# A small vision tower on eight cores: which half of a product is copied out of PSUM first, and which engine splits two weight matrices when

## The chip, the cores and the metric

The program runs on all 8 cores of one Trainium2 chip, one image on each core, with no exchange between them. The metric is the device time of the slowest core in microseconds (us).

## The reference

Each image of 3 x 128 x 128 is cut into 64 patches. With two class rows that makes S = 66 rows of D = 192. After an embedding and a small attention with complex scores, four transformer layers follow. Layers 1 and 3 have eight experts beside the dense feed-forward block; each row uses the two experts with the largest gate values. Cut to what matters here:

```python
for i in range(4):
    nx = t5_layer_norm(h, ln1[i])
    q, k, v = (nx @ w for w in (attn_q[i], attn_k[i], attn_v[i]))     # 12 heads of 64
    attn = softmax(q @ k.T + bias)
    h = h + (attn @ v) @ attn_o[i]
    nx = t5_layer_norm(h, ln2[i])
    y = relu(nx @ ffn_wi[i]) @ ffn_wo[i]
    if i in (1, 3):
        logits = nx @ gate_w                          # 8 experts
        vals, idx = top_k(logits, 2)
        cw = weights of the two experts, softmax(vals)
        y += sum(cw[:, e] * (gelu(nx @ w1[e]) @ w2[e]) for e in range(8))
    h = h + y
```

## The kernel before

Every weight matrix is one slot of 128 x 1152 fp32 in SBUF. To keep accuracy TensorE multiplies with a high and a low part of each: ScalarE writes the high part (`split[:, 0]`, a copy in the type fp32r, line 747), and VectorE or GpSimd then subtracts it from the raw matrix to get the low part (`split[:, 1]`, `low_parts`, line 281). The 52 matrices that are split so are numbered in the order of their use (`SPLITS`): 0 to 4 are layer 0, 5 to 25 layer 1, 26 to 30 layer 2, 31 to 51 layer 3. `LOW_BY_POOL` says once and for all which of them GpSimd does; in this text P15 is GpSimd's subtraction of matrix 15 and D16 VectorE's of matrix 16. From 15 to 26 and from 40 to 51 the odd ones are GpSimd's and the even ones VectorE's. P15 and P41 are the matrices of expert 5's first product (layer 1 and layer 3), D16 and D40 those of the second products of experts 2 and 1.

Nothing is scheduled by a planner: each engine has its own list of instructions, written by hand, and semaphores order them. Where in its list an engine makes which subtractions is set by tables of limits: `POOL_LOWS[layer]` (GpSimd: behind the first and the second inverse root of a layer), `DVE_LOWS[layer]` (VectorE: ahead of the feed-forward blocks), `HIGHS[layer]` (ScalarE), and `ahead(layer, e)` inside the blocks of an expert layer. A limit is the number of the first matrix that isn't done yet; each engine goes on from where it stopped.

SyncE loads the raw matrices in order into eight slots. The load of matrix m waits until the low part of m - 8 is done (line 324), and a load that waits holds up all those behind it.

The attention of a layer ends in two halves of six heads. For half 0, TensorE transposes the probabilities, then `inverse_sums_spread(0)` writes the inverse sums of the softmax, spread over the rows of each head, into PSUM (`scores(0)[:, 1]`), then `context(0)` writes the product with v into the other bank (`scores(0)[:, 0]`), then `context(1)` and `inverse_sums_spread(1)` do the same for half 1. `scores(0)` is the pair of banks `sc` of the profile, `scores(1)` is `big` 0 and 1. ScalarE copies the context out of PSUM into `ctxT` (line 747), VectorE multiplies `ctxT` by the spread rows, which it reads out of PSUM (line 1050), and `out_products` (o_raw, line 405) multiply with the output matrix.

An expert layer goes on so: the row sum goes to GpSimd, which takes the inverse root (lines 349 and 350). VectorE waits for it and does the subtraction that `DVE_LOWS` gives it (D16 or D40). It then scales the gate values (line 1066) and half of the dense block's hidden rows (line 1068), and finds the two largest gate values (`two_largest`, lines 941 to 944): line 942 subtracts the largest from the second, 66 x 1. ScalarE takes the exponential of that (line 871), then loads the table for GELU and makes the hidden rows of expert 1 (line 866). VectorE works out the weights of the experts (`expert_weights`, lines 949 to 954) and sets `cw_ready`. GpSimd makes no subtraction between its root and `cw_ready`; P15 and P41 come behind that.

The nine blocks (dense, then eight experts) then follow in TensorE's order `block_order`: first products of block e + 2, second products of block e - 1, and between them the transposes of the hidden rows (`turn(e)`, line 468). `turn(e)` waits until VectorE has read the transposes of block e - 1 out of PSUM: two casts to the high part (line 1078) and two subtractions to the low part (line 931). Behind these, VectorE adds block e - 2 to the row (lines 965 and 966) and makes the subtractions up to `ahead(layer, e)`; that is 16 in block 0 and 18 in block 1 of layer 1, and 42 in block 0 of layer 3.

Of the kernel before, what the change touches and what calls it, by code (L numbers as in the profile page):

```python
# [7 lines left out]
ALU = mybir.AluOpType  # L8
# [9 lines left out]
S, PATCHES, CLS = 66, 64, 2  # L18
# [5 lines left out]
KT = F // 128  # L24
# [6 lines left out]
HP = HG // 2  # L31
# [55 lines left out]

LOW_BY_POOL = {m for m in range(len(SPLITS)) if 3 <= m < 16 or 27 < m < 40 or m % 2 and m > 14}

POOL_LOWS = ((8, 10), (15, 15), (33, 35), (40, 40))  # L90
DVE_LOWS = (0, 17, 28, 41)
HIGHS = ((7, 8, 10, 11, 13), (14, 15, 17, 18), (32, 33, 35, 36, 37), (38, 39, 41, 42))
LAST_LOWS, LAST_HIGHS = (29, len(SPLITS)), (32, len(SPLITS))

# [12 lines left out]
def vit_tower(nc, weights, patches, tok_w, rows, wcomplex, buckets, features, out):  # L107
    with ExitStack() as ctx:
        def sb(name, shape, dt=F32):
            return ctx.enter_context(nc.sbuf_tensor(name, shape, dt))  # L110

        def sem(name):
            return ctx.enter_context(nc.semaphore(name))
# [53 lines left out]
        ctxT = sb("ctxT", [128, KT, S])  # L167
# [9 lines left out]
        def bank(name):  # L177
# [26 lines left out]
        bias_full, emb_full, xt_full, c_full, qT_full, kT_full, s_full, pT_full, ctx_full, spread_full, cctx_full = (  # L204
            sem(n) for n in ("bias_full", "emb_full", "xt_full", "c_full", "qT_full", "kT_full", "s_full", "pT_full",
                             "ctx_full", "spread_full", "cctx_full"))
# [5 lines left out]
        qa_ready, ka_ready, v_ready, qT_ready, kTa_ready, pT_ready, ctxa_ready = (  # L212
            sem(n) for n in ("qa_ready", "ka_ready", "v_ready", "qT_ready", "kTa_ready", "pT_ready", "ctxa_ready"))
# [4 lines left out]
        xd_ready, qd_ready, kd_ready, kTd_ready, mag_ready, sub_ready, vd_ready, sums_ready, ctxd_ready = (  # L218
            sem(n) for n in ("xd_ready", "qd_ready", "kd_ready", "kTd_ready", "mag_ready", "sub_ready", "vd_ready", "sums_ready",
                             "ctxd_ready"))  # L220
# [5 lines left out]
        def ln_no(layer, which):  # L226

            return 1 + 2 * layer + which - 1
# [37 lines left out]
        def low_by(m):  # L266

            return int(m in LOW_BY_POOL)
# [5 lines left out]
        def low_parts(engine, wait_on, parity, at, upto):  # L274

            upto = min(upto, len(SPLITS))
            for m in range(at, upto):
                if low_by(m) == parity:
                    wait_on.wait_ge(hi_ready, m + 1)
                    w = split[m % SPLIT_SLOTS]  # L280
                    engine.tensor_tensor(w[:, 1, :], raw[m % RAW_SLOTS][:, 0:SLOT], w[:, 0, :].bitcast(F32),  # L281
                                         ALU.subtract).then_inc(lo_ready[parity], 1)
            return max(at, upto)

        def scores(half):

            return (sc01, big01)[half]
# [53 lines left out]
        def _(pool):  # L341
# [42 lines left out]
            for layer in range(LAYERS):  # L384
                for which in (1, 2):
                    k = ln_no(layer, which)
                    if k > 1:
                        pool.wait_ge(ms_ready, k - 1)
                        inverse_root(rstd[:, k:k + 1], ms[:, k:k + 1], EPS_RMS).then_inc(rstd_ready, 1)
                    split_at = low_parts(nc.gpsimd, pool, 1, split_at, POOL_LOWS[layer][which - 1])  # L390
                if layer in MOE_LAYERS:
# [351 lines left out]
        def _(act):  # L743
            hid_no = Tally()

            def copy(dst, src):
                return nc.scalar.activation(dst, src, ACT.Copy)  # L747
# [44 lines left out]
            split_at = high_parts(0, 1)  # L792
# [9 lines left out]
            split_at = high_parts(split_at, 2)  # L802
# [12 lines left out]
            split_at = high_parts(split_at, 3)  # L815
# [3 lines left out]
            split_at = high_parts(split_at, 6)  # L819

            for layer in range(LAYERS):
                k = ln_no(layer, 1)
                x_main(k)
                if layer:
                    mean_square(k)
                else:
                    act.wait_ge(rstd_ready, 2)
                    act.wait_ge(xt_full, 4)
                    scaled(h[:, :], h[:, :], rstd_ln[:, 1:2]).then_inc(h_scaled, 1)
                if layer - 1 in MOE_LAYERS:  # L830
                    table_of(ACT.Exp)
                split_at = high_parts(split_at, HIGHS[layer][0])

                act.wait_ge(rstd_ready, k + 2)
                for half in range(2):
                    act.wait_ge(proj_full["k"], 2 * layer + half + 1)
                    scaled(tok["k"][:, half * HALF:(half + 1) * HALF], big[1 + 2 * half][0:S, 0:HALF], rstd[:, k:k + 1]).then_inc(ka_ready, 1)
                    act.wait_ge(qT_full, 2 * layer + half + 2)
                    copy(qkT[:, half].rearrange("p x j n -> p (x j n)"), tp[half][:, 0:KT * S]).then_inc(qT_ready, 1)
                    split_at = high_parts(split_at, HIGHS[layer][1])  # L840
                for half in range(2):
                    act.wait_ge(low_full, 2 * layer + half + 1)
                    nc.scalar.activation(prob[:, half].rearrange("p (b j) n -> p b (j n)", b=2), scores(half)[0:S, :, 0:HP * S], ACT.Exp).then_inc(exp_ready, 1)
                    if half == 0:
                        transposed_probs(2 * (layer + 1), 0)
                act.wait_ge(proj_full["v"], 2 * layer + 2)
                scaled(tok["v"][:, HALF:2 * HALF], big[3][0:S, 0:HALF], rstd[:, k:k + 1]).then_inc(v_ready, 1)
                transposed_probs(2 * (layer + 1), 1)
                for half in range(2):
                    act.wait_ge(ctx_full, 2 * layer + half + 1)  # L850
                    copy(ctxT[:, half * HP:(half + 1) * HP, :], scores(half)[:, 0, 0:HP * S].rearrange("p (j n) -> p j n", j=HP)).then_inc(ctxa_ready, 1)
                split_at = high_parts(split_at, HIGHS[layer][2])

                k = ln_no(layer, 2)
                x_main(k)
                mean_square(k)
                split_at = high_parts(split_at, HIGHS[layer][3])
                act.wait_ge(rstd_ready, k + 2)
                for e in range(blocks_of(layer)):
                    n = ffn_no(layer, e)  # L860
                    if n >= 2:

                        act.wait_ge(hT_full, 2 * (n - 1))
                    for b in range(2 if e else 1):
                        act.wait_ge(hid_full, 2 * n + b + 1)
                        nc.scalar.activation(hid[n % 2][:, b * HALF:(b + 1) * HALF], hid_banks(e)[b][0:S, 0:HALF],  # L866
                                             ACT.Gelu if e else ACT.Relu, scale=rstd[:, k:k + 1]).then_inc(hid_a_ready, 1)
                    if layer in MOE_LAYERS and e == 0:

                        act.wait_ge(diff_ready, MOE_LAYERS.index(layer) + 1)  # L870
                        nc.scalar.activation(gsc[:, 1:2], gsc[:, 0:1], ACT.Exp).then_inc(ediff_ready, 1)
                    if layer not in MOE_LAYERS:
                        for part in range(2):
                            act.wait_ge(hT_full, 2 * n + part + 1)
                            copy(hidT_hi[n % 2][:, part * KT // 2:(part + 1) * KT // 2, :],
                                 tp[part][:, 0:KT // 2 * S].rearrange("p (j n) -> p j n", j=KT // 2)).then_inc(hTa_ready, 1)
                    if layer not in MOE_LAYERS:
                        split_at = high_parts(split_at, HIGHS[layer][4])
                    elif e != blocks_of(layer) - 2:
                        split_at = high_parts(split_at, min(ahead(layer, e), LAST_HIGHS[MOE_LAYERS.index(layer)]))  # L880
# [6 lines left out]
        def _(dve):  # L887
# [110 lines left out]
            split_at = low_parts(nc.vector, dve, 0, 0, 1)  # L998
# [13 lines left out]
            split_at = low_parts(nc.vector, dve, 0, split_at, 3)  # L1012
# [13 lines left out]
            for layer in range(LAYERS):  # L1026
# [17 lines left out]
                        nc.vector.tensor_scalar(tok["v"][:, 0:HALF], big[2][0:S, 0:HALF], rstd[:, k:k + 1], None, ALU.mult).then_inc(vd_ready, 1)  # L1044
                for half in range(2):

                    dve.wait_ge(spread_full, 2 * layer + half + 1)
                    dve.wait_ge(ctxa_ready, 2 * layer + half + 1)
                    part = ctxT[:, half * HP:(half + 1) * HP, :].rearrange("p j n -> p (j n)")
                    nc.vector.tensor_tensor(part, part, scores(half)[:, 1, 0:HP * S], ALU.mult).then_inc(ctxd_ready, 1)  # L1050
                dve.wait_ge(o_full, layer + 1)
                dve.wait_ge(h_scaled, 1)

# [3 lines left out]
                k = ln_no(layer, 2)  # L1057
                x_tail(k)
                dve.wait_ge(rstd_ready, k + 2)
                split_at = low_parts(nc.vector, dve, 0, split_at, DVE_LOWS[layer])  # L1060
                for e in range(blocks_of(layer)):
                    n = ffn_no(layer, e)
                    if e == 0:
# [31 lines left out]
                    if layer in MOE_LAYERS and e < blocks_of(layer) - 2:  # L1095
                        split_at = low_parts(nc.vector, dve, 0, split_at, ahead(layer, e))
# [100 lines left out]
```

## Time and the profile before

| | us |
|---|---|
| median of 3 runs | 189.1 (189.07 to 189.67) |
| profiled execution | 189.24 |
| its span, slowest core (cores 0 and 7) | 187.7 |
| its span, fastest core (core 6) | 184.4 |
| around the span, 189.24 - 187.70 | 1.54 |

Busy time of core 0: PE (TensorE matmul) 173.0 us, DVE (VectorE) 102.7, ACT (ScalarE) 115.0, POOL (GpSimd) 121.2. All rows are of core 0 where nothing else is said.

How to read the rows: in the timeline a row has the start in us from the span's start, the length in us, the engine, the line of the kernel, the operation, output and inputs, shapes and count; neighbours of one kind are merged. In brackets stands the idle time of the engine ahead of the row and what ended it. PEld is TensorE's weight load, which stands ahead of each matmul. In the chain, "issue" is time in which the engine waited for nothing that the profile shows.

### The profile page before, as it was taken

Reading aid. Unit: us, or ns where it says so; the run is one execution under the profiler, and the core shown is the slowest. Engines: PE = TensorE matmul, PEld = TensorE weight load, DVE = VectorE, ACT = ScalarE, POOL = GpSimd, SP = SyncE. Lnnn points to the kernel's source line nnn. Section 1 sums busy time; section 2 is a strip of 40 time slices with the busy share of each in tenths; the row PEclk is TensorE's granted clock in tenths of the full one; section 3 lists DMA queues with packets and bytes.
Section 4 is the critical chain, followed back from the end, with each engine's and each line's share of the span. In section 5 each row is a group of like instructions: output and inputs, shape, how many; then the busy total and the mean of one; then the engine's idle time right before and its main releaser. Section 6 shows DMA issues by size and latency. Waiting matters only on the chain.

```text
span 187.7 us, 4799 instructions; the slowest of 8 cores (184.4 to 187.7 us)
## 1 busy us (share of the span) xinstructions
PE 173.0 (92%) x1563; PEld 120.2 (64%) x1563; DVE 102.7 (55%) x252; ACT 115.0 (61%) x188; POOL 121.2 (65%) x82
## 2 busy tenths in 40 slices
PE   5799999999989998999999799988999899999991
PEld 2435453577566775678888667756577567788890
DVE  1046775335242446758779733532335479999562
ACT  3017974467676584898777446675467679993200
POOL 4010032699698992099999639919897708999701
PEclk9999996999999999999999999999999999999998
DMA  6894999997835576019999993660747660830000
GB/s 103 211 302 145 207 302 314 329 283 228 252 99 180 157 232 241 7 24 335 302 318 351 321 339 116 192 229 9 232 146 231 165 235 7 258 123 0 3 0 11
DMA packets 9979, 35.36 MB, mean 188 GB/s; under 512 B 1973, under 2 KB 2595, under 8 KB 9957
## 3 DMA queue, kind: packets, MB, share of 16 engines
q1 hardware_dynamic: 9957, 35.07, 60.5%
q8 instruction: 13, 0.21, 0.5%
q14 instruction: 9, 0.07, 0.2%
HBM read 35.01 MB, written 0.06 MB: 187 GB/s over the span
## 4 chain that ended last, share of the span: by engine, by line
PE 79%; issue 6%; ACT 4%; DVE 4%; DMA 3%; SPq 1%; POOLq 0%; DVEq 0%; ACTq 0%
PE big L405 56%; PE sc L405 13%; PE tp L468 7%; DMA rows_sb<-rows 3%; PE tp L473 2%; ACT split L747 1%; ACT xT_hi L750 1%; PE tp L461 1%; DVE mag L1002 1%; SPq L307 1%; PE tp L463 1%; DVE h_pad L1054 0%; PE tp L405 0%; ACT L773 0%; ACT hidT_hi L747 0%
## 5 line engine op out<-in xcount | busy, mean ns | idle before, releaser
L281 POOL TENSOR_TENSOR split<-raw,split 128x1152 fp32r<-128x1152 f32 x27 | 80.2, 2992 | 7.7 <-ACT split L747 6.4
L747 ACT ACTIVATE split<-raw 128x1152 fp32r<-128x1152 f32 x40 | 45.4, 1161 | 6.0 <-DMA raw<-weights 6.0
L405 PE MATMUL big<-split,xT_hi 128*66 128x384 f32 (+1 forms) x192 | 35.0, 352 | 1.1 <-ACT xT_hi L750 0.5
L281 DVE TENSOR_TENSOR split<-raw,split 128x1152 fp32r<-128x1152 f32 x13 | 24.6, 1895 | 3.8 <-POOL rstd L350 2.0
L405 PE MATMUL big<-split,hidT_hi 128*66 128x192 f32 x240 | 25.5, 255 | 0.8 <-ACT hidT_hi L747 0.8
L405 PEld LDWEIGHTS big<-split,hidT_hi 128*66 128x66 f32 x240 | 21.7, 137 | 5.0 <-issue 4.8
L405 PEld LDWEIGHTS big<-split,xT_hi 128*66 128x66 f32 (+1 forms) x192 | 15.9, 135 | 13.3 <-issue 10.9
L405 PE MATMUL big<-warm 128*128 128x512 bf16 x74 | 21.7, 435 | 1.9 <-DVE warm L981 1.9
L281 POOL TENSOR_TENSOR split<-wc_sb,split 128x1152 fp32r<-128x1152 f32 x6 | 18.2, 3028 | 7.5 <-DVE cw L954 6.3
L405 PE MATMUL big<-split,xT_lo 128*66 128x384 f32 (+1 forms) x96 | 20.7, 338 | 0.0
L1078 DVE CAST hidT_hi<-tp 128x198 fp32r<-128x198 f32 x36 | 11.3, 356 | 8.8 <-PE tp L468 8.4
L866 ACT ACTIVATE hid<-big,rstd 66x384 f32<-66x384 f32 x20 | 10.6, 573 | 7.7 <-PE big L405 7.6
L405 PEld LDWEIGHTS big<-warm 128*128 128x128 bf16 x74 | 7.4, 111 | 10.8 <-issue 7.0
L405 PE MATMUL big<-split,hidT_lo 128*66 128x192 f32 x120 | 13.9, 251 | 0.0
L931 DVE TENSOR_TENSOR hidT_lo<-tp,hidT_hi 128x198 fp32r<-128x198 f32 x40 | 12.5, 353 | 1.9 <-ACT hidT_hi L747 1.9
L468 PE MATMUL tp<-ident,hid 66*128 66x66 f32 x120 | 11.3, 228 | 1.7 <-DVE hidT_lo L931 1.4
L468 PEld LDWEIGHTS tp<-ident,hid 66*128 66x128 f32 x120 | 9.6, 142 | 4.2 <-issue 4.0
L1034 DVE TENSOR_SCALAR q_tok<-big,rstd 66x384 f32<-66x384 f32 x8 | 4.9, 614 | 13.1 <-PE big L405 13.1
L405 PE MATMUL sc<-split,xT_hi 128*66 128x384 f32 (+1 forms) x64 | 11.7, 352 | 0.0
L405 PEld LDWEIGHTS big<-split,hidT_lo 128*66 128x66 f32 x120 | 11.6, 137 | 0.0
L405 PEld LDWEIGHTS big<-split,xT_lo 128*66 128x66 f32 (+1 forms) x96 | 9.2, 135 | 2.5
L281 POOL TENSOR_TENSOR split<-tokw,split 128x1152 fp32r<-128x1152 f32 x4 | 10.5, 2634 | 0.0
(160 smaller groups left out, 256.7 us busy)
## 6 DMA issues: line engine op xcount, KB each, us to landing
raw<-weights SPq DMA_DIRECT2D x40, 576.0 KB, 6.6
tokw<-weights SPq DMA_DIRECT2D x6, 576.0 KB, 5.0
wc_sb<-weights SPq DMA_DIRECT2D x6, 576.0 KB, 5.6
o_raw<-weights SPq DMA_DIRECT2D x4, 576.0 KB, 9.3
wc_sb<-wcomplex SPq DMA_DIRECT2D x1, 768.0 KB, 7.6
tokw<-tok_w SPq DMA_DIRECT2D x3, 192.0 KB, 5.2
bias<-bias_rows SPq DMA_DIRECT2D x1, 204.2 KB
patch_sb<-patches SPq DMA_DIRECT2D x1, 198.0 KB, 2.7
```

Source lines behind the costliest of these rows:

```text
L281: engine.tensor_tensor(w[:, 1, :], raw[m % RAW_SLOTS][:, 0:SLOT], w[:, 0, :].bitcast(F32), ALU.subtract).then_inc(lo_ready[parity], 1)
L307: sp.dma_start(tokw_sb[:, ks, :], tok_w[:, ks, :]).then_inc(in_tok[part], 16)
L405: return nc.tensor.matmul(out_ap, lhsT, rhs, start=first, stop=last, **kw)
L461: nc.tensor.transpose(tp[0][:, 0:S], src[:, 0:HEAD], ident[0:S, 0:S]).then_inc(xt_full, 1)
L463: nc.tensor.transpose(tp[1][:, 0:S], src[:, HEAD:], ident[0:S, 0:S]).then_inc(xt_full, 1)
L468: last = nc.tensor.transpose(bank_ap[:, n * S:(n + 1) * S], src[:, j * 128:(j + 1) * 128], ident[0:S, 0:S])
L473: last = nc.tensor.transpose(tp[g][0:S, j * S:(j + 1) * S], prob[:, g, j, :], ident[0:S, 0:S])
L747: return nc.scalar.activation(dst, src, ACT.Copy)
L866: nc.scalar.activation(hid[n % 2][:, b * HALF:(b + 1) * HALF], hid_banks(e)[b][0:S, 0:HALF], ACT.Gelu if e else ACT.Relu, scale=rstd[:, k: ...
L931: return nc.vector.tensor_tensor(dst, whole, hi.bitcast(F32), ALU.subtract)
L1034: nc.vector.tensor_scalar(tok["q"][:, half * HALF:(half + 1) * HALF], big[2 * half][0:S, 0:HALF], rstd[:, k:k + 1], None, ALU.mult).then_i ...
L1078: nc.vector.tensor_copy(hi[:, part_of[part], :], tiles(tp[part])).then_inc(hTd_ready, 1)
```

## The change

- In all four layers the two inputs of half 0 change places. ScalarE waits for the spread rows instead of the context and copies those into `ctxT`; VectorE waits for the context instead of the spread rows and multiplies it out of PSUM. Half 1 stays as it was, and TensorE's order too.
- `DVE_LOWS` and the call that used it go. Only D16 and D40 were made there; they move to the next place where VectorE makes subtractions, D16 behind block 1 of layer 1 and D40 behind block 0 of layer 3 (behind the experts' weights).
- `POOL_LOWS` of layers 1 and 3 goes up from 15 to 16 and from 40 to 42 behind the second root, so that P15 and P41 come straight behind the root, ahead of the wait for `cw_ready`.

```diff
-POOL_LOWS = ((8, 10), (15, 15), (33, 35), (40, 40))
-DVE_LOWS = (0, 17, 28, 41)
+POOL_LOWS = ((8, 10), (15, 16), (33, 35), (40, 42))
...
-                for half in range(2):
-                    act.wait_ge(ctx_full, 2 * layer + half + 1)
-                    copy(ctxT[:, half * HP:(half + 1) * HP, :], scores(half)[:, 0, 0:HP * S].rearrange("p (j n) -> p j n", j=HP)).then_inc(ctxa_ready, 1)
+                act.wait_ge(spread_full, 2 * layer + 1)
+                copy(ctxT[:, 0:HP, :], scores(0)[:, 1, 0:HP * S].rearrange("p (j n) -> p j n", j=HP)).then_inc(ctxa_ready, 1)
+                act.wait_ge(ctx_full, 2 * layer + 2)
+                copy(ctxT[:, HP:KT, :], scores(1)[:, 0, 0:HP * S].rearrange("p (j n) -> p j n", j=HP)).then_inc(ctxa_ready, 1)
...
-                    dve.wait_ge(spread_full, 2 * layer + half + 1)
+                    dve.wait_ge(spread_full if half else ctx_full, 2 * layer + half + 1)
                     dve.wait_ge(ctxa_ready, 2 * layer + half + 1)
                     part = ctxT[:, half * HP:(half + 1) * HP, :].rearrange("p j n -> p (j n)")
-                    nc.vector.tensor_tensor(part, part, scores(half)[:, 1, 0:HP * S], ALU.mult).then_inc(ctxd_ready, 1)
+                    nc.vector.tensor_tensor(part, part, scores(half)[:, half, 0:HP * S], ALU.mult).then_inc(ctxd_ready, 1)
...
                 x_tail(k)
                 dve.wait_ge(rstd_ready, k + 2)
-                split_at = low_parts(nc.vector, dve, 0, split_at, DVE_LOWS[layer])
                 for e in range(blocks_of(layer)):
```

## Rows read from the trace of the kernel before

**Rows 1.** The page, part 4: the chain that ended last, by engine.

```profile
PE 79%; issue 6%; ACT 4%; DVE 4%; DMA 3%; SPq 1%; POOLq 0%; DVEq 0%; ACTq 0%
```

**Rows 2.** The list of cores: span and mean granted clock of TensorE.

```profile
core 0: 187.7 us, clock 0.987
...
core 3: 187.6 us, clock 0.982
```

**Rows 3.** Timeline of core 0 by engine, end of layer 1.

```profile
99.73 3.90 DVE L281 TENSOR_TENSOR split<-raw,split 128x1152 fp32r<-128x1152 f32 x1 [0.17 <-DVE h_pad L966]
99.73 2.68 POOL L281 TENSOR_TENSOR split<-raw,split 128x1152 fp32r<-128x1152 f32 x1
104.97 0.56 PE L468 MATMUL tp<-ident,hid 66*128 66x66 f32 x6 [1.39 <-DVE hidT_lo L931]
```

**Rows 4.** Timeline of core 3 by engine, the same place.

```profile
101.00 1.36 DVE L281 TENSOR_TENSOR split<-raw,split 128x1152 fp32r<-128x1152 f32 x1 [0.17 <-DVE h_pad L966]
102.19 0.70 PE L405 MATMUL big<-split,hidT_lo 128*66 128x192 f32 x6
102.73 0.54 PE L468 MATMUL tp<-ident,hid 66*128 66x66 f32 x6
```

**Rows 5.** Windows, cores 0, 3: length; busy (count) PE, PEld, DVE, ACT, POOL; clock; DMA; GB/s.

```profile
28.00:36.00 8.00, 7.36 (x33) 3.40 (x33) 4.06 (x13) 4.04 (x5) 2.78 (x7) 0.79 0.99 322
...
28.00:36.00 8.00, 7.38 (x23) 3.26 (x24) 3.43 (x12) 3.11 (x5) 2.17 (x6) 0.57 1.00 323
```

**Rows 6.** Timeline of core 0, end of the attention of layer 1.

```profile
66.28 0.57 PE L405 MATMUL sc<-ident,rc 66*64 66x66 f32 x12
66.45 0.50 ACT L747 ACTIVATE probT<-tp 66x396 f32<-66x396 f32 x1
66.68 0.52 PE L405 MATMUL sc<-probT,v_tok 66*64 66x66 f32 x12
67.03 0.19 DVE L936 RECIPROCAL rc<-rc 66x6 f32<-66x6 f32 x1
67.31 0.34 ACT L747 ACTIVATE ctxT<-sc 128x198 f32<-128x198 f32 x1 [0.36 <-PE sc L405]
67.75 0.36 DVE L1050 TENSOR_TENSOR ctxT<-ctxT,sc 128x198 f32<-128x198 f32 x1 [0.53 <-ACT ctxT L747]
68.23 1.82 PEld L405 LDWEIGHTS big<-o_raw,ctxT 128*66 128x66 f32 x12 [0.24 <-issue]
68.31 0.36 DVE L1050 TENSOR_TENSOR ctxT<-ctxT,big 128x198 f32<-128x198 f32 x1 [0.20 <-ACT ctxT L747]
```

**Rows 7.** Timeline of core 0, the weight loads of layer 0's output products.

```profile
46.02 1.82 PEld L405 LDWEIGHTS big<-o_raw,ctxT 128*66 128x66 f32 x12 [0.16 <-issue]
```

**Rows 8.** Timeline of core 0, from the second root of layer 1.

```profile
72.53 0.56 POOL L350 TENSOR_TENSOR rstd<-rstd,exponent 66x1 f32<-66x1 f32 x1
73.27 1.36 DVE L281 TENSOR_TENSOR split<-raw,split 128x1152 fp32r<-128x1152 f32 x1 [1.02 <-POOL rstd L350]
75.47 0.16 DVE L942 TENSOR_TENSOR gsc<-top 66x1 f32<-66x1 f32 x1
78.08 0.75 PE L468 MATMUL tp<-ident,hid 66*128 66x66 f32 x6
79.36 2.68 POOL L281 TENSOR_TENSOR split<-wc_sb,split 128x1152 fp32r<-128x1152 f32 x1 [6.26 <-DVE cw L954]
```

**Rows 9.** Timeline of core 0 by engine, the same place of layer 3.

```profile
148.06 1.15 ACT L747 ACTIVATE split<-raw 128x1152 fp32r<-128x1152 f32 x1
151.62 0.16 DVE L942 TENSOR_TENSOR gsc<-top 66x1 f32<-66x1 f32 x1
155.60 0.63 DVE L1078 CAST hidT_hi<-tp 128x198 fp32r<-128x198 f32 x2 [0.17 <-DVE cw L954]
156.70 2.83 DVE L281 TENSOR_TENSOR split<-raw,split 128x1152 fp32r<-128x1152 f32 x1
158.31 0.54 PE L468 MATMUL tp<-ident,hid 66*128 66x66 f32 x6
```

## The prediction, made before the changed kernel ran

> **What bounds the kernel now.** I read the chain of waits first. TensorE holds 79% of it [rows 1], so a change gains only where TensorE stands still, or where a chain of small steps on other engines feeds it. Next I took the list of cores: the time is that of the slowest, and two very different cores share that place, core 0 with 187.7 us and core 3 with 187.6 [rows 2]. The timeline tells why.
>
> On core 0, at the end of layer 1, VectorE's subtraction D26 and GpSimd's P27 start in the same instant, 99.73. P27 takes 2.68 and D26 3.90, so VectorE stood until GpSimd was through and then needed 1.22 more. Its casts for block 7 came that much later, and TensorE's last turn waits 1.39 us for VectorE [rows 3]. On core 3 VectorE was first: D26 takes 1.36, and the turn begins at 102.73, 0.16 before the modelled end of the products ahead of it (102.19 + 0.70) [rows 4]. The lost race costs core 0 thus 1.39 + 0.16 = 1.55 us. Core 3 is as slow for another reason: from 28 to 36 us its granted clock is 0.57 of full speed, on core 0 it is 0.79 [rows 5]. Both are mixtures of the upper level (2.4 GHz) and the lower (1.2 GHz). TensorE is busy 7.4 of the 8 us on both, so the work that core 3 gets done there is less by up to (0.79 - 0.57) x 8 = 1.8 us at full clock. Nothing of the change runs before 40 us; this loss stays, on whichever core it falls.
>
> The other places of interest are the gap ahead of the output products [rows 6, 7] and the opening of the two expert layers [rows 8, 9].
>
> **Half 0 of the context, four layers.** Now ScalarE copies the context from 67.31 to 67.65, VectorE multiplies from 67.75 to 68.11, and TensorE's weight loads for the output products start at 68.23 after 0.24 idle [rows 6]. After the change ScalarE needs the spread rows, done at 66.28 + 0.57 = 66.85, but is busy with the transposed probabilities until 66.95; its copy of 0.34 ends at 67.29. The context is done at 66.68 + 0.52 = 67.20 and VectorE's reciprocal at 67.22, so the copy is last: with the same 0.10 from copy to multiply VectorE runs from 67.39 to 67.75, and with the same 0.12 to the loads TensorE may go on at 67.87. It is free at 68.23 - 0.24 = 67.99 [rows 6]. The gap closes with 0.12 to spare. The second half is not moved: its multiply ends at 68.31 + 0.36 = 68.67, and the seventh load, half of 1.82 behind 67.99, comes at 68.90. Counts and lengths of instructions stay the same. Gain: 0.24 in layers 1 to 3, whose rows are alike, and 0.16 in layer 0 [rows 7], 3 x 0.24 + 0.16 = 0.88 us. If the cover of 0.12 is gone, the gain shrinks by what is lacking; bounds 0 and 0.88, and I take 0.88.
>
> **The race at the end of layer 1.** P15 leaves the place behind the experts' weights, where it ran 2.68 from 79.36 [rows 8], so GpSimd is one subtraction further on in the blocks, while VectorE gets D16 in addition behind block 1. There P17 is running (from 79.36, until 82.04); D16 waits for its end, P19 then waits for D16, and the two engines alternate from there. VectorE's own work between two subtractions is at least the casts and low parts, 1.10 (155.60 to 156.70 [rows 9]), and the addition of a block on top. It asks some 1.1 to 1.8 us into a P of 2.68, and waits 0.9 to 1.6 each time; neither a simultaneous start nor a whole lost P is in reach. The delay of its casts lies beside a turn that comes later. So the 1.55 go on a core that loses the race now, and nothing on one that wins it. I keep 0.05 for a late turn: 1.50. Bounds 0 and 1.55.
>
> **P15 and P41 beside the routing.** GpSimd's root ends at 72.53 + 0.56 = 73.09, and P15, whose high part is long done, follows at once: 73.09 + 2.68 = 75.77. VectorE loses D16 there (73.27, 1.36 [rows 8]) and reaches the gate values sooner. But line 942, the subtraction of the two largest, reads two SBUF tensors. It now runs from 75.47 to 75.63 [rows 8]. Whether an operation of 66 x 1 waits for a P that is running is not in the trace. The nearest row with two SBUF inputs is D26: it waited for all of P27 [rows 3]; so did D42 for the rest of P41 (2.83 against 1.36 [rows 9, 4]). The nearest row with one such input is a reciprocal of 0.19 in the middle of GpSimd's P13, not slowed [rows 6]. Line 942 is the first kind, so I let it wait: it ends 0.14 to 0.30 later than now in layer 1 (75.77, plus at most its own 0.16); I take 0.2. In layer 3 P41 waits for its high part, 148.06 + 1.15 = 149.21, some 0.15 more for the signal, and ends at 152.04, against 151.62 + 0.16 = 151.78 now [rows 9]: 0.26 to 0.42 later, I take 0.3. Behind line 942 wait ScalarE's exponential, the GELU table, the hidden rows of block 1 and TensorE's turn(1), which even now takes 0.75 [rows 8] where a turn without a wait takes 0.54 [rows 9]. So it all reaches the end: +0.5 us, bounds -0.42 (no wait, and both stalls of 0.21 go) and +0.72.
>
> The Trainium skill speaks against this part: "SBUF — State Buffer", section "SBUF: two separate sides", says that VectorE and GpSimd share a port pair as an exclusive lock, which a VectorE operation with two SBUF inputs has to win from a GpSimd operation that reads SBUF, for the whole instruction. The 3.90 of D26 agrees, its 2.68 + 1.22 being the whole of P27 and the rest of its own; no run here shows it for a tiny operation. By that rule the forecast below stands; without it the first rival holds.
>
> **D40 in the blocks of layer 3, and SyncE's loads.** D40 now follows the experts' weights, where the casts of block 1 begin at 155.60; with 1.36 more these end 1.36 later. Casts and low parts end at 155.60 + 1.36 + 1.10 = 158.06, and some 0.25 for the signal makes 158.31, which is just when turn(2) begins [rows 9] (both move alike with line 942). From there VectorE and GpSimd alternate as in layer 1. Cost 0 to 0.4, I take 0.1. Load 23 waits for P15 and goes 6.3 us sooner (82.04 to 75.77); load 24 waits for D16 and goes at 83.3 instead of 82.04, where load 23 held it; load 48 waits for D40 and goes later by as much as D40 moves, from behind the root to 155.60, some six us, and load 49 behind it is now held by load 48 instead of P41. ScalarE copies 24 and 48 blocks later, so I cost these at nothing; if load 24 is not covered, it costs at most its 1.2.
>
> **The sum.** Core 0: 187.70 - 0.88 - 1.50 + 0.5 + 0.1 = 185.92. With 1.54 around the span 187.46; the profiled execution is 0.14 above the median, so 187.3 us.
>
> **Rivals.**
> (a) A core with core 3's clock sets the time. It has no race to win back: 187.6 - 0.88 + 0.6 = 187.3, as a median 188.7. For it: the profiled execution has such a core. Against: had one of these also lost the race, the time would have been 1.5 above 189.2, and the three runs go to 189.67 only.
> (b) Line 942 does not wait. Then -0.42 in place of +0.5: 186.4.
> (c) The output products wait for something else, and the change does not close the gap it aims at: 187.3 + 0.88 = 188.2. Against: the 0.12 to spare.
> (d) Slower: in layer 3 P43 takes the port ahead of D40. Then VectorE waits 2.68 more with the casts of block 1 behind it, turn(2) is late by all of that since nothing covers it: 190.0. It decides itself by whether the high part of matrix 43 is there when the experts' weights are done. ScalarE makes it behind the hidden rows of block 1 and a copy of 1.15, so D40 should be about 1 us ahead.
>
> **How the numbers follow.** Forecast 187.3 with 0.42; (a) 0.25; (b) 0.2; (c) 0.07; (d) 0.06. The range goes from just under (b) to just over (a): 186.1 to 189.0. A measurement can tell about 0.3% from no change here, that is 188.5 and 189.7. The forecast, (b), (c) and a few of (a)'s executions are below: 0.73; most of (a) lies within: 0.21; (d) above: 0.06.
>
> **What would show it.** In the changed kernel's profile: no idle ahead of the output products' weight loads; at the end of layer 1 no VectorE subtraction of 3.9 and no idle of 1.39 ahead of a turn, on any core; line 942 longer than 0.16 in both expert layers, ending as P15 and P41 end, and turn(1) longer than 0.75; in layer 3 every D from 42 on with a wait of about 1 us, and turn(2) without idle. If line 942 stays at 0.16, (b) is right; if a D of over 3.5 us turns up anywhere, the alternation failed; if the slowest core is one with a clock of about 0.6 between 28 and 36 us, it is (a).

## The result and the profile after

The changed kernel takes 187.57 us (median of 13 runs, 185.73 to 188.87), the kernel before beside it 189.31 (13 runs, 188.84 to 190.72). The ratio is 0.989, with a 95% interval of 0.9866 to 0.9914; the medians differ by 1.74 us. Three of the 13 executions of the changed kernel lie more than 1.5% above its fastest and count as slow: the ratio leaves them out, and the median of the other ten is 187.4. The profiled execution took 187.54, and its slowest core is core 3 with 185.97 us.

The chain of waits by engine (the page's part 4) and the list of cores of the changed kernel. TensorE's share of the chain rose from the 79% of [rows 1]; the slowest core has a granted clock of 0.991, against 0.987 and 0.982 for the two of [rows 2].

```profile
PE 81%; issue 5%; ACT 4%; DMA 3%; DVE 3%; SPq 1%; POOLq 0%; DVEq 0%; ACTq 0%
```

```profile
core 0: 184.0 us, clock 1.000
core 1: 185.9 us, clock 0.991
...
core 3: 186.0 us, clock 0.991
```

Core 3 of the changed kernel may be laid beside core 0 of the kernel before, because their clocks agree in the stretch that differs most between cores. The windows from 28 to 36 us, core 3 first and then core 0, answer to [rows 5]: core 3 now has the 0.79 that core 0 had there, core 0 has the full clock.

```profile
28.00:36.00 8.00, 7.36 (x33) 3.44 (x33) 4.06 (x13) 4.04 (x5) 2.79 (x7) 0.79 1.00 332
...
28.00:36.00 8.00, 7.65 (x47) 4.17 (x49) 4.26 (x14) 5.03 (x7) 3.60 (x7) 1.00 1.01 330
```

Lines 281, 405, 468 and 747 of the kernel before are 280, 404, 467 and 746 in the changed one; in the experiments some numbers shift by one in the same way.

The stages of these two cores follow. Each length is the difference of two starts in the timelines: TensorE's first output product of a layer's attention (named O0 to O3) and VectorE's first scaling of q in a layer (Q1 to Q3). Before, O1 to Q2 on core 0 is 68.26 to 112.45; after, on core 3, 67.93 to 110.64. The stages of a column add up to its span within 0.02.

| stage | before, core 0 | after, core 3 | difference |
|---|---|---|---|
| start to O0 (holds half 0 of layer 0) | 46.05 | 45.90 | -0.15 |
| O0 to Q1 | 12.45 | 12.49 | +0.04 |
| Q1 to O1 (attention of layer 1) | 9.76 | 9.54 | -0.22 |
| O1 to Q2 (experts of layer 1) | 44.19 | 42.71 | -1.48 |
| Q2 to O2 | 9.76 | 9.55 | -0.21 |
| O2 to Q3 | 12.44 | 12.50 | +0.06 |
| Q3 to O3 | 9.76 | 9.69 | -0.07 |
| O3 to the end (experts of layer 3) | 43.29 | 43.61 | +0.32 |
| span | 187.70 | 185.97 | -1.73 |

Almost all of it lies in one stage. Before, five cores needed 44.09 to 44.19 us from O1 to Q2 and three (3, 4 and 6) 42.53 to 42.55; after, all eight need 42.65 to 42.73.

Timeline of core 3 by engine, end of the attention of layer 1, in answer to [rows 6]:

```profile
66.83 0.34 ACT L746 ACTIVATE ctxT<-sc 128x198 f32<-128x198 f32 x1
67.27 0.36 DVE L1050 TENSOR_TENSOR ctxT<-ctxT,sc 128x198 f32<-128x198 f32 x1 [0.17 <-ACT ctxT L746]
67.45 0.55 PE L404 MATMUL big<-ident,rc 66*64 66x66 f32 x12
67.92 1.82 PEld L404 LDWEIGHTS big<-o_raw,ctxT 128*66 128x66 f32 x12
68.18 0.36 DVE L1050 TENSOR_TENSOR ctxT<-ctxT,big 128x198 f32<-128x198 f32 x1 [0.55 <-ACT ctxT L746]
```

The weight loads have no idle ahead of them any more. Half 0 is finished at 67.27 + 0.36 = 67.63, 0.29 before the loads begin. The second half is done at 68.54, before the seventh load (67.92 + 0.91 = 68.83).

The same core at the second root of layer 1, in answer to [rows 8]:

```profile
72.76 2.65 POOL L280 TENSOR_TENSOR split<-wc_sb,split 128x1152 fp32r<-128x1152 f32 x1
74.85 0.58 DVE L942 TENSOR_TENSOR gsc<-top 66x1 f32<-66x1 f32 x1
75.52 0.20 ACT L871 ACTIVATE gsc<-gsc 66x1 f32<-66x1 f32 x1 [1.43 <-DVE gsc L942]
75.74 1.28 ACT L866 ACT_TABLE_LOAD   x1
77.78 0.82 PE L467 MATMUL tp<-ident,hid 66*128 66x66 f32 x6
79.91 2.83 DVE L280 TENSOR_TENSOR split<-raw,split 128x1152 fp32r<-128x1152 f32 x1
```

P15 ends at 75.41 and line 942, begun at 74.85, at 75.43: it takes 0.58 instead of 0.16. Behind it come the exponential, the table load and turn(1), which takes 0.82 instead of 0.75. The last row is D16, in its new place in the blocks.

The opening of layer 3, in answer to [rows 9], shows the same, with line 942 ending at 150.03 and P41 at 150.01. D40 (153.75) comes before P43 (154.93) and takes 1.36, so it does not wait; turn(2) at 156.55 has no idle ahead of it.

```profile
147.34 2.67 POOL L280 TENSOR_TENSOR split<-raw,split 128x1152 fp32r<-128x1152 f32 x1
149.31 0.72 DVE L942 TENSOR_TENSOR gsc<-top 66x1 f32<-66x1 f32 x1
152.35 0.84 PE L467 MATMUL tp<-ident,hid 66*128 66x66 f32 x6
153.75 1.36 DVE L280 TENSOR_TENSOR split<-raw,split 128x1152 fp32r<-128x1152 f32 x1 [0.17 <-ACT split L746]
154.93 2.73 POOL L280 TENSOR_TENSOR split<-raw,split 128x1152 fp32r<-128x1152 f32 x1 [4.92 <-ACT split L746]
156.12 2.75 DVE L280 TENSOR_TENSOR split<-raw,split 128x1152 fp32r<-128x1152 f32 x1
156.55 0.54 PE L467 MATMUL tp<-ident,hid 66*128 66x66 f32 x6
```

The end of layer 1, in answer to [rows 3, 4]:

```profile
99.50 2.01 DVE L280 TENSOR_TENSOR split<-raw,split 128x1152 fp32r<-128x1152 f32 x1 [0.17 <-DVE h_pad L966]
103.19 0.54 PE L467 MATMUL tp<-ident,hid 66*128 66x66 f32 x6
```

D26 now takes 2.01 to 2.08 on every core, where it took 3.90 or 1.36, and no core has an idle of 1.39 ahead of the turn.

### The profile page after: what moved, and what is told of

Read it like the earlier page. It is cut to its first block, busy times and chain, and to the rows that moved or that the text cites. A ratio compares the mean times of both kernels' runs of the same rounds, so it can differ in the third digit from the quotient of the medians.

```text
span 185.9 us, 4799 instructions; the slowest of 8 cores (184.0 to 186.0 us)
## 1 busy us (share of the span) xinstructions
PE 172.7 (93%) x1563; PEld 120.0 (65%) x1563; DVE 105.7 (57%) x252; ACT 115.2 (62%) x188; POOL 119.9 (64%) x82
## 4 chain that ended last, share of the span: by engine, by line
PE 81%; issue 5%; ACT 4%; DMA 3%; DVE 3%; SPq 1%; POOLq 0%; DVEq 0%; ACTq 0%
PE big L404 57%; PE sc L404 13%; PE tp L467 7%; DMA rows_sb<-rows 3%; PE tp L472 2%; ACT split L746 1%; PE tp L460 1%; DVE mag L1002 1%; SPq L306 1%; ACT xT_hi L749 1%; PE tp L462 1%; DVE h_pad L1054 0%; PE tp L404 0%; ACT L772 0%; ACT hidT_hi L746 0%
## 5 line engine op out<-in xcount | busy, mean ns | idle before, releaser
L280 POOL TENSOR_TENSOR split<-raw,split 128x1152 fp32r<-128x1152 f32 x27 | 78.8, 2938 | 11.7 <-ACT split L746 6.9
L280 DVE TENSOR_TENSOR split<-raw,split 128x1152 fp32r<-128x1152 f32 x13 | 26.3, 2020 | 1.9 <-DVE h_pad L966 0.9
L866 ACT ACTIVATE hid<-sc,rstd 66x384 f32<-66x384 f32 x16 | 8.4, 576 | 3.9 <-PE sc L404 3.9
```

## The experiments

My theory going in: the race is worth 1.5 us, half 0 some 0.9, and the wait of line 942 costs about 0.5. The rival: the routing step costs nothing that reaches the end, or the gain is half 0's and the race a property of single executions. Medians are of the slowest core, whose clock varies from execution to execution; so beside each ratio I give the stage lengths, which, lost races aside, agree within some 0.15 us from core to core.

**Half 0 alone.** The two tables and the call of VectorE's subtractions stay as before.

```diff
-POOL_LOWS = ((8, 10), (15, 16), (33, 35), (40, 42))
+POOL_LOWS = ((8, 10), (15, 15), (33, 35), (40, 40))
+DVE_LOWS = (0, 17, 28, 41)
...
                 dve.wait_ge(rstd_ready, k + 2)
+                split_at = low_parts(nc.vector, dve, 0, split_at, DVE_LOWS[layer])
```

> Only the change of half 0: spread rows copied, context multiplied out of PSUM; D16, D40, P15 and P41 stay where they were. Theory: the idle ahead of the output products' weight loads (0.24, in layer 0 0.16) goes, so that the stretch from a layer's first query scaling to its output products is 0.2 us shorter in each layer; the race at the end of layer 1 stays, with D26 of 3.9 us on some cores and 1.36 on others. Layers 1 and 3 keep their turn(1) of 0.75. Time about 0.6 us under before (ratio 0.997). Rival: the race hangs on so little that the half alone decides it, then D26 is the same on all cores, and the time is 2 us lower (all win) or does not move (all lose).

189.02 us, against 189.13 for the kernel before on the same chip: ratio 0.9986 (0.9953 to 1.0019), not to be told from no change; the 0.997 expected lies within the interval too. The stages show that half 0 does its part: Q1 to O1 and Q2 to O2 are 9.54 to 9.60 on all cores against 9.76. But O1 to Q2 is 44.11 to 44.21 on seven cores and 42.55 on one: the race is still there. Core 0, end of layer 1, in the timeline:

```profile
98.28 3.90 DVE L281 TENSOR_TENSOR split<-raw,split 128x1152 fp32r<-128x1152 f32 x1 [0.17 <-DVE h_pad L967]
103.53 0.56 PE L468 MATMUL tp<-ident,hid 66*128 66x66 f32 x6 [1.37 <-DVE hidT_lo L932]
```

On core 6 the lost race is one subtraction earlier, at D24, and D26 then waits for a part only:

```profile
93.89 3.90 DVE L281 TENSOR_TENSOR split<-raw,split 128x1152 fp32r<-128x1152 f32 x1 [0.17 <-DVE h_pad L967]
...
99.37 2.17 DVE L281 TENSOR_TENSOR split<-raw,split 128x1152 fp32r<-128x1152 f32 x1 [0.17 <-DVE h_pad L967]
```

Half 0 alone also gives something back in layer 3: O3 to the end is 43.43 to 43.53, against 43.27 to 43.40 before. Core 0 there:

```profile
144.10 2.63 POOL L281 TENSOR_TENSOR split<-wc_sb,split 128x1152 fp32r<-128x1152 f32 x1 [1.34 <-ACT split L747]
146.81 0.22 POOL L349 TENSOR_SCALAR rstd<-ms 66x1 f32<-66x1 f32 x1
...
147.92 1.36 DVE L281 TENSOR_TENSOR split<-raw,split 128x1152 fp32r<-128x1152 f32 x1 [1.15 <-POOL rstd L350]
...
152.60 0.84 PE L468 MATMUL tp<-ident,hid 66*128 66x66 f32 x6
```

The squares for the root are summed at 146.34 + 0.19 = 146.53, but GpSimd is in a subtraction until 146.73, so the root starts 0.28 behind the squares. In the kernel before that distance was 0.16 (148.32 behind 148.16). D40 and the routing behind it are thus 0.13 later, and turn(1) takes 0.84 for 0.76.

**The moves alone.** The kernel before with the new tables and without the call; half 0 stays as it was.

```diff
-POOL_LOWS = ((8, 10), (15, 15), (33, 35), (40, 40))
-DVE_LOWS = (0, 17, 28, 41)
+POOL_LOWS = ((8, 10), (15, 16), (33, 35), (40, 42))
...
-                split_at = low_parts(nc.vector, dve, 0, split_at, DVE_LOWS[layer])
```

> Only the moves of the subtractions: P15 and P41 behind the root, D16 and D40 in the blocks; half 0 as before. Theory: no core loses a race, every D from 16 on waits about 1 us for the P that is running, no idle of 1.39 ahead of a turn; line 942 takes 0.6 and 0.73 instead of 0.16. Layer 1 gains 1.45 on a core that lost the race and loses 0.1 on one that won it, layer 3 loses 0.25. The idle of 0.24 ahead of the output products stays. Time 1.0 us under before (ratio 0.994 to 0.995). Rival: the half was needed too for the alternation, then a D of over 3.5 us stays.

187.76 us, ratio 0.9928 (0.9895 to 0.996). O1 to Q2 is 42.61 to 42.71 on all eight cores, O3 to the end 43.52 to 43.59, and the attention stages of layers 1 and 2 stay at 9.76; that of layer 3 is 9.89 to 9.91 on all eight, where before five cores had 9.76 and three 9.91. So the moves alone bring nearly the whole gain, and the race is the reason: 44.15 - 42.66 = 1.49 on a core that lost it.

**The race won by other means.** The kernel before, and in block 6 of layer 1 the subtraction goes ahead of the addition of the block, so that VectorE asks about 0.6 us earlier. Nothing else changes.

```diff
+                    if (layer, e) == (1, 6):
+                        split_at = low_parts(nc.vector, dve, 0, split_at, ahead(layer, e))
                     if e >= 2:
...
```

> The kernel before, with one instruction moved: in block 6 of layer 1 VectorE makes D26 ahead of adding block 4 instead of behind it, half a us sooner. Theory (the race costs 1.55 us): D26 starts ahead of P27 on all cores, takes 1.36 to 2.0 and no turn waits for it; the stretch from layer 1's output products to layer 2's first query scaling is 42.5 us on all cores instead of 42.5 on some and 44.1 on others. Time 0.9 to 1.5 us under before (ratio 0.992 to 0.995), as another slow core may then set it. Rival: D26 is not what the turn waits for; then the idle ahead of it stays on some cores and the time does not move.

187.93 us, ratio 0.9935 (0.9908 to 0.9962); O1 to Q2 is 42.52 to 42.59 on all cores. Core 0:

```profile
96.40 1.84 DVE L281 TENSOR_TENSOR split<-raw,split 128x1152 fp32r<-128x1152 f32 x1
98.16 0.40 DVE L966 SCALAR_TENSOR_TENSOR h_pad<-big,cw,h_pad 66x192 f32<-66x192 f32 x1
```

D26 begins 3.27 behind D24 (93.13) here, and 3.85 in the kernel before (99.73 - 95.88): 0.58 earlier, by the length of the addition and the idle behind it. It takes 1.81 to 1.88, that is 1.36 and a wait for P25, and no core loses. Three earlier subtractions of VectorE in the kernel before, core 0, show how the race comes about:

```profile
84.25 1.65 DVE L281 TENSOR_TENSOR split<-raw,split 128x1152 fp32r<-128x1152 f32 x1 [0.17 <-DVE h_pad L965]
...
92.03 1.38 DVE L281 TENSOR_TENSOR split<-tokw,split 128x1152 fp32r<-128x1152 f32 x1 [0.17 <-DVE h_pad L966]
...
95.88 1.36 DVE L281 TENSOR_TENSOR split<-raw,split 128x1152 fp32r<-128x1152 f32 x1 [0.17 <-DVE h_pad L966]
```

Each waits for GpSimd less than the one before it: 0.29 for D18, 0.02 for D22, nothing for D24. VectorE asks a little later each time, until D26 begins together with P27. The tie is the end of a slow drift.

This run prices the race by itself: 44.15 - 42.55 = 1.6 us of a stage. It also shows that no step of the change is needed for that part: two lines in one block do it.

**Both subtractions behind the root.** The changed kernel with VectorE's call kept, so that D16 and D40 meet a running P15 and P41.

```diff
+DVE_LOWS = (0, 17, 28, 41)
...
                 dve.wait_ge(rstd_ready, k + 2)
+                split_at = low_parts(nc.vector, dve, 0, split_at, DVE_LOWS[layer])
```

> The whole change, but VectorE keeps D16 and D40 ahead of the gate values, as before: P15 and D16 then stand side by side behind the root, and so do P41 and D40. Theory (of two subtractions at once the second waits for all of the first): D16 takes 3.7 to 3.9 instead of 1.36, line 942 and turn(1) come 2.2 to 2.5 us later than in the kernel before; in layer 3 either D40 waits like that or P41 waits and then line 942 for its end, 1.8 to 2.5. Against the change 4 us more, 191.5 us, slower than before (ratio 1.01 to 1.015). Rival: the two engines only share the port's bandwidth, then both subtractions lengthen by some tenths and the time stays near the change's.

193.31 us, ratio 1.022 (1.0192 to 1.0249), more than I had expected. Core 0, second root of layer 1:

```profile
70.10 2.66 POOL L281 TENSOR_TENSOR split<-wc_sb,split 128x1152 fp32r<-128x1152 f32 x1
70.30 3.67 DVE L281 TENSOR_TENSOR split<-raw,split 128x1152 fp32r<-128x1152 f32 x1 [1.02 <-POOL rstd L350]
74.82 0.16 DVE L943 TENSOR_TENSOR gsc<-top 66x1 f32<-66x1 f32 x1
```

D16 waits until P15 ends at 72.76 and is through at 73.97. Line 942 ends 4.88 behind the start of P15 (74.98 - 70.10), in the changed kernel 2.67 (75.43 - 72.76): 2.2 later. D40 does the same (3.69). The stages lose 2.2 (layer 1, 44.85 to 44.93 on seven cores; the eighth, which is the slowest, has 46.10 and a D20 of 3.85, a lost race of its own) and 3.0 (layer 3, 46.55 to 46.65) against the changed kernel. The further 0.8 of layer 3 goes with other late subtractions there: D42 takes 3.75 to 3.84 on four cores, and on the other four D44 3.13 to 3.17. So taking VectorE's subtraction away from behind the root is what lets GpSimd go on there.

**Line 942 with a scalar operand.** The changed kernel; the subtraction of the two largest gate values takes the first as a per-partition scalar, and one tensor instead of two.

```diff
-nc.vector.tensor_tensor(gsc[:, 0:1], top[:, 1:2], top[:, 0:1], ALU.subtract)
+nc.vector.tensor_scalar(gsc[:, 0:1], top[:, 1:2], top[:, 0:1], None, ALU.subtract)
```

> The whole change, and line 942 as an operation with one SBUF tensor and a scalar per row instead of two SBUF tensors; same result, same number of instructions. Theory (two SBUF tensors wait for GpSimd's subtraction): the line takes 0.16 again while P15 and P41 run, the exponential starts 0.4 to 0.6 us sooner than with the change, turn(1) takes 0.54 instead of 0.85 and 0.99; 0.25 us less in layer 1 and 0.45 in layer 3, so 0.7 us under the change and 2.4 under before (ratio 0.986). Rival: every VectorE operation that reads and writes SBUF waits; then the line stays at 0.6 and 0.73 and the time that of the change, 1.7 under before.

187.07 us, ratio 0.9881 (0.9834 to 0.9929). Core 0, layer 1:

```profile
71.01 2.66 POOL L280 TENSOR_TENSOR split<-wc_sb,split 128x1152 fp32r<-128x1152 f32 x1
73.09 0.21 DVE L942 TENSOR_SCALAR gsc<-top 66x1 f32<-66x1 f32 x1
73.39 0.20 ACT L871 ACTIVATE gsc<-gsc 66x1 f32<-66x1 f32 x1 [1.07 <-DVE gsc L942]
73.90 1.28 ACT L866 ACT_TABLE_LOAD   x1 [0.30 <-PE sc L404]
75.19 1.05 ACT L866 ACTIVATE hid<-sc,rstd 66x384 f32<-66x384 f32 x2
76.01 0.75 PE L467 MATMUL tp<-ident,hid 66*128 66x66 f32 x6
```

Line 942 takes 0.21 while P15 runs on until 73.67. It doesn't wait, and turn(1) is back at 0.75. The stages are 42.56 to 42.62 and 43.31 to 43.42, against 42.65 to 42.73 and 43.55 to 43.63 of the changed kernel. The wait of line 942 cost thus about 0.1 us in layer 1 and 0.2 in layer 3. But turn(1) stays at 0.75: the fourth row tells why. With the exponential done at 73.59, ScalarE begins the load of the GELU table only at 73.90, when TensorE's products are there. The table load is next late.

**The table ahead of its wait.** The same, and the GELU table is loaded right behind the exponential.

```diff
 nc.scalar.activation(gsc[:, 1:2], gsc[:, 0:1], ACT.Exp).then_inc(ediff_ready, 1)
+table_of(ACT.Gelu)
```

> The whole change, line 942 with one SBUF tensor as in the run before, and a one-element GELU behind ScalarE's exponential in the expert layers, so that the table of GELU (1.28 us) is loaded before ScalarE waits for the first products of block 1. Theory: with line 942 no longer waiting, turn(1) still took 0.75 because the table load waits for TensorE's products; loaded sooner, the hidden rows of block 1 start 0.1 to 0.3 us sooner and turn(1) takes 0.55 to 0.65. 0.1 to 0.2 us less in each expert layer than with the scalar alone, 0.6 us under the change. Rival: the small operation costs what the earlier load gives (it takes 0.2), then turn(1) stays at 0.75.

187.19 us, ratio 0.9911 (0.9877 to 0.9945). Core 0, layer 1 and layer 3:

```profile
72.78 0.20 ACT L871 ACTIVATE gsc<-gsc 66x1 f32<-66x1 f32 x1 [1.06 <-DVE gsc L943]
73.00 1.28 ACT L772 ACT_TABLE_LOAD   x1
74.30 0.20 ACT L772 ACTIVATE table_bait<-table_bait 1x1 f32<-1x1 f32 x1
74.40 1.02 ACT L866 ACTIVATE hid<-sc,rstd 66x384 f32<-66x384 f32 x2
...
150.87 1.36 DVE L280 TENSOR_TENSOR split<-raw,split 128x1152 fp32r<-128x1152 f32 x1 [0.17 <-DVE cw L955]
...
152.69 0.63 DVE L932 TENSOR_TENSOR hidT_lo<-tp,hidT_hi 128x198 fp32r<-128x198 f32 x2
...
153.56 0.56 PE L467 MATMUL tp<-ident,hid 66*128 66x66 f32 x6
```

The table load follows the exponential at once, turn(1) takes 0.59 in both layers, and O1 to Q2 falls by another 0.2 to 42.35 to 42.38. In layer 3 nothing is gained (43.29 to 43.43): there turn(2) at 153.56 waits for the low parts that end at 153.31, and these stand behind D40 and the casts. This is the cost of D40's new place, hidden until turn(1) was quicker.

**GpSimd's tables as before, VectorE's call removed.** The changed kernel without P15 and P41 beside the routing, so that only VectorE's subtraction leaves the place behind the root.

```diff
-POOL_LOWS = ((8, 10), (15, 16), (33, 35), (40, 42))
+POOL_LOWS = ((8, 10), (15, 15), (33, 35), (40, 40))
```

> Half 0 and D16 and D40 in the blocks as in the change, but P15 and P41 behind the experts' weights, as before. Theory: nothing runs beside line 942 (0.16), turn(1) takes 0.75, and layer 1 and layer 3 are 0.1 and 0.2 us shorter than with the change; D40 starts 0.04 us ahead of P41 behind the weights and takes 1.36, the two engines alternate from there, GpSimd one subtraction later than with the change but ahead of its use. Time 0.2 to 0.4 us under the change: the move of P15 and P41 gives nothing by itself. Rival: GpSimd needs the earlier start, then a turn or a first product waits for VectorE or for a low part in the blocks, or P41 starts first and D40 takes 3.9, and the time is 1 to 3 us above the change's.

187.1 us, ratio 0.9897 (0.9874 to 0.9919). Line 942 takes 0.16, turn(1) 0.75, and the stages are 42.56 to 42.65 and 43.31 to 43.42, as with the scalar operand. So the race is won by VectorE's move; that GpSimd goes on behind the root adds only the wait of line 942. Core 0, layer 3:

```profile
151.05 1.36 DVE L280 TENSOR_TENSOR split<-raw,split 128x1152 fp32r<-128x1152 f32 x1 [0.17 <-ACT split L746]
151.08 7.64 POOL L280 TENSOR_TENSOR split<-raw,split 128x1152 fp32r<-128x1152 f32 x2 [6.25 <-ACT split L746]
```

D40 is only 0.03 us ahead of P41 here. That is so on all eight cores, and all had D40 at 1.36, but it is narrow.

**The changed kernel again.** It ran without an edit on one chip with three of the others: both subtractions behind the root, the table ahead of its wait, and GpSimd's tables as before.

> The change itself, on the same chip as the three others, for comparing them. Every theory: 1.5 to 1.8 us under before (ratio 0.989 to 0.992), line 942 of 0.6 and 0.73, turn(1) of 0.84.

187.8 us, ratio 0.9934 (0.9904 to 0.9964), with the stages of its first run (42.64 to 42.73 and 43.55 to 43.63). Of its medians on two chips, 187.57 and 187.8, neither is as low as the 187.1 of GpSimd's tables as before. Of the 0.7 between these two the stages account for some 0.3; in five of the ten executions here a core at a clock of 0.976 is the slowest, in none of the five there.

**The best of the parts.** The changed kernel with GpSimd's tables as before, and the GELU table loaded behind the exponential.

```diff
-POOL_LOWS = ((8, 10), (15, 16), (33, 35), (40, 42))
+POOL_LOWS = ((8, 10), (15, 15), (33, 35), (40, 40))
...
+                        table_of(ACT.Gelu)
```

> As the run in which P15 and P41 stay behind the experts' weights (half 0 changed, D16 and D40 in the blocks), with the early load of the GELU table on top. Theory: line 942 takes 0.16 and turn(1) 0.59 in both layers; layer 1 is 0.2 us shorter than without the early table (42.4 from its output products to layer 2's first query scaling, against 42.6); layer 3 gains less than 0.1, since turn(2) then waits for VectorE, which made D40 ahead of the casts of block 1. Time 0.2 to 0.3 us under that run, 0.6 under the change, 2.2 under before (ratio 0.988). Rival: turn(2) of layer 3 is not held by D40; then layer 3 gains 0.2 as well, 43.15 from its output products to the end.

186.75 us, ratio 0.9862 (0.9812 to 0.9912). Its stages are 42.37 to 42.41 and 43.35 to 43.44, some 0.3 and 0.2 below the changed kernel's on every core. It is faster than the kernel before by its interval. Against the changed kernel the intervals overlap, and the stages alone speak for it. Core 0, turn(1) and turn(2) of layer 3, the latter without idle:

```profile
151.11 0.59 PE L467 MATMUL tp<-ident,hid 66*128 66x66 f32 x6
...
155.20 0.56 PE L467 MATMUL tp<-ident,hid 66*128 66x66 f32 x6
```

## Why the prediction held, and where it did not

The forecast was 187.3, the median is 187.57. The terms of its sum, beside what the stages of the runs give:

| term | forecast | measured | from |
|---|---|---|---|
| half 0, four layers | -0.88 | -0.79, then +0.15 given back | stages that end with O0 to O3, and those behind |
| race, on a core that lost it | -1.50 | -1.6 | block 6 alone, 44.15 to 42.55 |
| line 942, layers 1 and 3 | +0.5 | +0.3 | change against scalar operand |
| D40 | +0.1 | 0 | turn(2) without idle |
| whole | -1.78 | -1.73 | core 3 after, core 0 before |

The -0.79 is 0.15 + 0.22 + 0.21 from the stages above and 0.21 for layer 3, where the moves alone have 9.89 to 9.91 and the change 9.69 to 9.71. The measured terms make -1.94; the 0.21 missing from the whole are nearly all in the experts and the attention of layer 3, where core 0 before happened to be at the short end (9.76 and 43.29, against up to 9.91 and 43.40 on others). In the moves alone all eight cores have the long attention of layer 3, so the moves may cost a core like this one some 0.15 there; no term of the forecast has that.

The whole came within 0.05 partly by luck. Four terms were off by 0.1 to 0.25, not all the same way, and core 0 gave 0.2 back in layer 3. The 0.14 that the forecast took off for the median did not hold either: over 13 executions the median of the kernel before, 189.31, is above its profiled 189.24.

- **The race** was read rightly in its place and its price. It was the largest term, and three runs carry it: the moves alone and the change in block 6 have no lost race on any core, half 0 alone still has it on seven. The alternation came as told: D16, D18, D24 and D26 take 2.84, 2.23, 2.1 and 2.0, which is 1.36 and a wait of 1.5 to 0.65. Only the first wait lies in the 0.9 to 1.6 of the forecast, the other five are 0.87 to 0.65: the drift that led to the tie before goes on, from a larger wait. That a tie stays out of reach is so for the six subtractions of layer 1 and not in general. The 0.05 for a late turn was not seen. And the prediction gave the merit to both moves. The run with GpSimd's tables as before shows that VectorE's is enough.
- **Half 0** closes the gap in all four layers. By its own reckoning of 0.12 from multiply to loads the cover is 67.92 - 67.63 - 0.12 = 0.17, where 0.12 was worked out. The term was oversized all the same: I took each gap of 0.24 as a gain, and the stage Q1 to O1 is shorter by 0.21. What I did not work out is that some 0.04 comes back in the stage behind: 12.45 to 12.49 after the attention layers 0 and 2, and 0.03 to 0.04 in the experts (means over the cores of 42.66 and 42.70, 43.56 and 43.59, the moves alone against the change), which is little beside the 0.1 between cores. Where in these stages it sits wasn't tried. Half 0 alone lost more in layer 3 to a root that GpSimd's subtraction held up.
- **Line 942** waits for the running subtraction in both layers and ends with it, 0.58 and 0.72 for 0.16, as the step said. Its price was sized at 0.2 and 0.3 and measured at 0.1 and 0.2. The Trainium skill, "SBUF — State Buffer", section "SBUF: two separate sides", was weighed there: by its port lock an operation of VectorE with two SBUF inputs that meets a running GpSimd operation which reads SBUF waits until that one ends. The trace agrees also for one of 66 x 1 (0.58 beside P15). What the prediction calls there the first rival is (b). The form with a scalar operand took 0.21 at the same place.
- **The step that failed** is in rival (b): that without the wait of line 942 "both stalls of 0.21 go". Without the wait, turn(1) stays at 0.75. The stall has a second cause, the load of the GELU table, which ScalarE begins only when TensorE's products are there. With the table loaded earlier most of it goes (0.59), in layer 1 with a gain of 0.2, in layer 3 with none, since turn(2) then waits.
- **D40 and the loads.** D40 came 1.18 before P43 (153.75 and 154.93), near the 1 us told, so rival (d) did not come. Its 0.1 was not paid in the change, as turn(1) at 0.84 left room. The loads cost nothing: from 60 to 110 us ScalarE's copies wait for a load once, 0.26, on core 3 after, and four times, 2.93 together, on core 0 before.
- **Rival (a)**, a core at a low clock, came in five of the 13 executions: their slowest core has 0.976 or 0.982. Four of them lie at 188.44 to 188.87, near the 188.7 worked out for it; the fifth is the 187.57 that is the median itself. So the median lies near where the two kinds meet. Where in these executions the clock was low is not known, as only the profiled one shows its stretches. The argument against (a), that no execution before lay 1.5 above 189.2, rested on three: of the 13 two lie at 190.62 and 190.72.

## What to carry to other kernels

When two engines share a resource that one holds for a whole instruction, look for two long instructions that start together: their order can differ from core to core, and the slowest core pays. Shift one of them by a fraction of its length, and price that shift alone before a larger move. When a stall is taken away, ask what is next late, ahead of counting it as gained.

## What I had not expected

- The race is decided by very little, and it moves. In half 0 alone one core lost it at D24 instead of D26, and 0.6 us of earlier asking (block 6) ends it on all eight cores.
- A subtraction of one column waits 0.4 to 0.6 us for GpSimd in one form (0.58 and 0.72), and in the form with a scalar operand takes 0.21 beside the same GpSimd subtraction.
- One table load of 1.28, moved to the place behind the exponential, is worth 0.2 us of layer 1, as much as the wait of line 942 costs in layer 3.
- In layer 3 the stage Q3 to O3 has two lengths: 9.76 on five cores and 9.91 on three before, 9.56 on four and 9.71 on four with half 0 alone. After the change all eight have the long one, 9.70, where the same stage of layer 2 is 9.76 and 9.55 on all. What sets these 0.15 us wasn't tried.
